# Parts of the queries and keys stored with 128 outer rows, the first group's values kept on chip, and the maxima begun earlier

**Profile.** One profiled execution on the slowest core, in us unless ns is written; L12 is line 12 of the kernel. 1 busy time (PEld: TensorE's weight loads), 2 busy tenths in 40 slices (PEclk: granted clock), 3 DMA queues, 4 the chain that ended last, 5 costly groups with the idle time before them and its releaser, 6 DMA issues. The chain is left out here.

```text
span 2386.1 us, 36457 instructions
## 1 busy us (share of the span) xinstructions
PE 2253.9 (94%) x13794; PEld 1257.7 (53%) x13794; DVE 1697.2 (71%) x2840; ACT 1449.7 (61%) x2833; POOL 223.6 (9%) x349
## 2 busy tenths in 40 slices
PE   4479999999999999999999999997999999999998
PEld 1244444444444444444444444433788888888886
DVE  0258899999889999799999889973534644643642
ACT  2123788877778877788877778886343343443442
POOL 2143100011100010100010100010000000000000
PEclk9788999999999999899999999999999999999999
DMA  6454200000700010110010400013101001100000
GB/s 236 135 201 158 75 13 13 13 23 25 259 28 20 20 36 25 57 38 20 20 33 28 163 10 6 6 58 110 45 19 35 28 7 35 33 11 26 9 9 10
DMA packets 72049, 125.01 MB, mean 52 GB/s; under 512 B 7809, under 2 KB 33153, under 8 KB 71681
## 3 DMA queue, kind: packets, MB, share of 16 engines
q1 hardware_dynamic: 62608, 107.91, 13.8%
q10 hardware_dynamic: 7248, 14.62, 1.7%
q0 software_dynamic: 2048, 0.56, 0.1%
HBM read 84.76 MB, written 51.90 MB: 57 GB/s over the span
## 5 line engine op out<-in xcount | busy, mean ns | idle before, releaser
L563 DVE TENSOR_REDUCE chunk_max<-psum 128x1 f32<-128x512 f32 (+3 forms) x2176 | 1311.5, 667 | 235.6 <-PE psum L386 130.6
L536 ACT ACTIVATE probs<-psum 128x512 f32<-128x512 f32 (+3 forms) x2304 | 1113.9, 598 | 308.1 <-PE psum L408 301.1
L408 PE MATMUL psum<-Qs,Ks 54*128 54x512 f32 (+3 forms) x2304 | 824.4, 448 | 1.8 <-ACT probs L536 0.3
L383 PE MATMUL psum<-Ks,Qs 52*128 52x512 f32 (+3 forms) x2304 | 756.3, 424 | 2.7 <-DVE chunk_max L563 0.5
L408 PEld LDWEIGHTS psum<-Qs,Ks 54*128 54x128 f32 x2304 | 378.9, 188 | 580.9 <-ACT probs L536 542.4
L425 PE MATMUL y_psum<-probs,Vs 128*32 128x512 f32 (+3 forms) x4608 | 583.8, 579 | 13.0 <-POOL probs L619 10.9
L383 PEld LDWEIGHTS psum<-Ks,Qs 52*128 52x128 f32 x2304 | 377.3, 189 | 71.4 <-DVE chunk_max L563 48.9
L873 PE MATMUL hid_psum<-hid_hi,Ks 128*128 128x512 f32 x1024 | 406.5, 397 | 0.0
L873 PE MATMUL hid_psum<-hid_lo,Ks 128*128 128x512 f32 x1024 | 404.5, 395 | 0.0
L1021 DVE TENSOR_TENSOR hid_lo<-full_f,hid_hi 128x512 fp32r<-128x512 f32 x192 | 134.8, 702 | 270.9 <-ACT hid_hi L941 269.8
L939 ACT ACTIVATE full_f<-hid_psum,scales 128x512 f32<-128x512 f32 x128 | 88.2, 689 | 311.5 <-PE hid_psum L873 287.1
(11 more groups left out here) (80 smaller groups left out, 1132.1 us busy)
## 6 DMA issues: line engine op xcount, KB each, us to landing
qk_rows_dram<-w_early SPq DMA_DIRECT2D x64, 256.0 KB
Ks<-qk_rows_dram SPq DMA_DIRECT2D x64, 136.0 KB
Vs<-v_ones_dram SPq DMA_DIRECT2D x32, 256.0 KB, 2.9
yT_dram<-acc ACTq DMA_DIRECT2D x32, 256.0 KB, 5.4
Ks<-ffn_w_copy_dram SPq DMA_DIRECT2D x16, 512.0 KB, 12.3
Qs<-qk_rows_dram SPq DMA_DIRECT2D x48, 144.0 KB
Ks<-qk_rows_dram SPq DMA_DIRECT2D x64, 80.0 KB
v_ones_dram<-acc SPq DMA_DIRECT2D x8, 512.0 KB, 3.6
```

What stands on the lines that cost most here:

```text
L383: mm = nc.tensor.matmul(psum[:, r % RINGS, at:at + w], Qs[rows, tb, slot, u * P:(u + 1) * P], Ks[rows, g % 2, c, slot, 0:w], start=True, s ...
L408: nc.tensor.matmul(psum[:, bank[e], 0:TB - skip], Ks[rows, g % 2, s // SUB, slot, (s % SUB) * P:(s % SUB + 1) * P], Qs[rows, tb, slot, ski ...
L536: nc.scalar.activation(probs[:, e % PSLOTS, 0:TB - skip], psum[:, bank[e], 0:TB - skip], ACT.Exp).then_inc(exp_done, 1)
L563: nc.vector.reduce_max(chunk_max[:, tb, half, slots[0]:slots[-1] + 1, u, c], psum[:, r % RINGS].rearrange("p (s k) -> p s k", s=len(slots) ...
```

**Old kernel.**

- time, median of 3: 2384.55 us
- the profiled execution: 2387.91 us, span 2386.1 us
- TensorE busy: 2253.9 us, 94% of the span
- VectorE busy: 1697.2 us, 71%
- ScalarE busy: 1449.7 us, 61%
- TensorE busy in 0 to 240 us: 156.7 us

**Task.**

```python
qkv = x @ W_attn + b_attn                      # x: 4096 x 256, float32
q, k, v = split(qkv, 3)                        # 16 heads of 16
att = einsum('bhtd,bhsd->bhts', q, k) / sqrt(16)
att = att + alibi_causal_mask                  # slope 2**-(h+1), causal
y = einsum('bhts,bhsd->bhtd', softmax(att), v)
x = layernorm(x + y @ W_proj + b_proj)
h = silu((x @ w1.T) * s1) * ((x @ w2.T) * s2)  # 256 -> 1024
h = gelu((h @ h1.T) * hs1); h = gelu((h @ h2.T) * hs2)   # exact gelu
x = layernorm(x + (h @ w3.T) * s3)             # 1024 -> 256
```

**Modification.** Parts go into a tensor of 512 rows per part, (part, channel, token), so that a unit is stored by one transfer whose outermost dimension has 128 rows. Queries and keys are loaded in pieces of 16 rows, one per half and part. Position rows have tensors of their own and, for the keys and for group 0's queries, are loaded ahead, the queries once and the keys once for each of two buffers. There are six slots for parts in place of four. Group 0's values are written on chip straight into the tile that the weighing reads, and only the other groups' go to DRAM. The units are put in another order, the near four tiles first, and 8 units in place of 16 stand ahead of the maxima; units that come after the last entry of the first list run behind it.

```diff
...
-PARTS = 3
+Q_PART = (0, 0, 1)
+K_PART = (0, 1, 0)
...
-CONST_DMAS = 3
+UNITS_FIRST = 8
+PART_SLOTS = 6
+CONST_DMAS = 3 + 2 * 2 + 2 * 2 * 2
...
-    first_units = [("qk", t, m) for t in range(NT) for m in (0, 2)]
-    units = first_units + [("v", t, half) for t in range(NT) for half in range(2)] + [
+    near, far = range(NT // 2), range(NT // 2, NT)
+    units = [("qk", t, m) for t in near for m in (0, 2)] + [("v", t, half) for t in near for half in range(2)] + [
+        ("qk", t, m) for t in far for m in (0, 2)] + [("v", t, half) for t in far for half in range(2)] + [
...
+    number = {unit: i for i, unit in enumerate(units)}
...
-    unit_after = {UNIT_EVERY * (i - len(first_units) + 1) - 1: i for i in range(len(first_units), UNITS)}
-    assert UNIT_EVERY * (UNITS - len(first_units)) <= len(ring_at[0][0])
+    unit_after = {UNIT_EVERY * (i - UNITS_FIRST + 1) - 1: i for i in range(UNITS_FIRST, UNITS)}
+    units_last = [i for r, i in unit_after.items() if r >= len(ring_at[0][0])]
...
-        parts = [shared.w_early[:, b].rearrange("p (c t) -> p c t", t=TB) for b in range(4)]
+        parts = [shared.w_early[:, b].rearrange("p (c t) -> p c t", t=TB) for b in range(PART_SLOTS)]
...
+        alibi_k_copied = sem("alibi_k_copied")
+        alibi_q_copied = sem("alibi_q_copied")
...
-        rows_of = dram["qk_rows"].rearrange("a (g s h) r (n t) -> a g h n r s t", s=2, h=2, t=TB)
+        part_rows = dram["parts"].rearrange("c (a g s h d) (n t) -> c a g h n d s t", a=2, s=2, h=2, d=D, t=TB)
...
                 at = HALF * half
-                src = rows_of[0, g, half, c]
-                queue.dma_start(Qs[at:at + ALIBI + 2 * D, c].bitcast(F32), src[0:ALIBI + 2 * D]).then_inc(q_loaded[c], DMA)
-                queue.dma_start(Qs[at + ALIBI + 2 * D:at + QK_ROWS, c].bitcast(F32), src[ALIBI:ALIBI + D]
-                                ).then_inc(q_loaded[c], DMA)
+                if g:
+                    src = dram["alibi_q_rows"].rearrange("(g s h) r (n t) -> g h n r s t", s=2, h=2, t=TB)
+                    queue.dma_start(Qs[at:at + ALIBI, c].bitcast(F32), src[g, half, c]).then_inc(q_loaded[c], DMA)
+                for n, part in enumerate(Q_PART):
+                    row = at + ALIBI + n * D
+                    queue.dma_start(Qs[row:row + D, c].bitcast(F32), part_rows[part, 0, g, half, c]).then_inc(q_loaded[c], DMA)
...
             for half in range(2):
-                at = HALF * half
-                src = rows_of[1, g, half, c]
-                sp.dma_start(Ks[at:at + ALIBI + D, g % 2, c].bitcast(F32), src[0:ALIBI + D]).then_inc(k_loaded[g % 2][c], DMA)
-                sp.dma_start(Ks[at + ALIBI + D:at + ROWS, g % 2, c].bitcast(F32), src[ALIBI:ALIBI + 2 * D + ONES]
-                             ).then_inc(k_loaded[g % 2][c], DMA)
+                for n, part in enumerate(K_PART):
+                    row = HALF * half + ALIBI + n * D
+                    sp.dma_start(Ks[row:row + D, g % 2, c].bitcast(F32), part_rows[part, 1, g, half, c]
+                                 ).then_inc(k_loaded[g % 2][c], DMA)
+        def load_k_constants(queue, p, loaded):
+            rows = dram["alibi_k_rows"].rearrange("r (n t) -> r n t", t=TB)
+            for at in (0, HALF):
+                for slot in range(2):
+                    queue.dma_start(Ks[at:at + ALIBI, p, :, slot].bitcast(F32), rows).then_inc(loaded, DMA)
+                    queue.dma_start(Ks[at + QK_ROWS:at + ROWS, p, :, slot].bitcast(F32), rows[2:4]).then_inc(loaded, DMA)
...
-        Q_DMAS, K_DMAS = 4, 4
-        def stored(queue, i):
-            queue.wait_ge(parts_stored[place[i] % 4], 2 * DMA * (place[i] // 4 + 1))
+        K_DMAS = 2 * len(K_PART)
+        def q_dmas(g):
+            return 2 * len(Q_PART) + 2 * (1 + len(Q_PART)) * g
+        def stored(queue, unit):
+            p = place[number[unit]]
+            queue.wait_ge(parts_stored[p % PART_SLOTS], DMA * (p // PART_SLOTS + 1))
...
             x_src = dram["xT"].rearrange("(k p) (n t) -> n p k t", p=P, t=TB)
-            part_dst = dram["qk_rows"][:, :, ALIBI:ALIBI + 2 * D].rearrange("a (b j) (c d) (n t) -> a b n c j d t",
-                                                                           j=P // D, d=D, t=TB)
+            part_dst = dram["parts"].rearrange("c (m p) (n t) -> n m p c t", p=P, t=TB)
             for k in range(KC):
...
             sp.dma_start(b_v, dram["b_v"]).then_inc(bias_loaded, DMA)
-            for t in range(1, NT):
+            for t in near[1:]:
                 sp.dma_start(x_at[t], x_src[t]).then_inc(x_loaded[t], DMA)
+            sp.wait_ge(alibi_k_copied, DMA)
+            load_k_constants(sp, 0, shared.const_loaded)
+            sp.wait_ge(alibi_q_copied, DMA)
+            near_alibi = dram["alibi_q_rows"].rearrange("(g s h) r (n t) -> g h s r n t", s=2, h=2, t=TB)
+            for half in range(2):
+                for slot in range(2):
+                    sp.dma_start(Qs[HALF * half:HALF * half + ALIBI, :, slot].bitcast(F32), near_alibi[0, half, slot]
+                                 ).then_inc(shared.const_loaded, DMA)
...
                 if kind == "qk":
-                    for c in range(2):
-                        sp.dma_start(part_dst[which // 2, which % 2, t, c], parts[place[i] % 4][:, c]
-                                     ).then_inc(parts_stored[place[i] % 4], DMA)
+                    slot = place[i] % PART_SLOTS
+                    sp.dma_start(part_dst[t, which], parts[slot].bitcast(F32)).then_inc(parts_stored[slot], DMA)
                 else:
                     at = SUB * t + 2 * which
-                    sp.dma_start(dram["v_ones"][:, at:at + 2], v_sb[place[i] % 2].rearrange("p s h x d -> p s (h x d)")
+                    sp.dma_start(dram["v_ones"][:, at:at + 2, 8 * D:], v_sb[place[i] % 2][:, :, 4:].rearrange("p s h x d -> p s (h x d)")
                                  ).then_inc(v_stored[place[i] % 2], DMA)
-            for i in range(len(first_units)):
-                _, t, m = units[i]
+            for i, (kind, t, which) in enumerate(units):
                 store_unit(i)
-                if m == 2 and t >= 1:
-                    if t == 1:
-                        sp.wait_ge(shared.alibi_copied, 3 * DMA)
-                    stored(sp, i - 2)
+                if (kind, t, which) == ("qk", 1, 2):
+                    for later in far:
+                        sp.dma_start(x_at[later], x_src[later]).then_inc(x_loaded[later], DMA)
+                if (kind, which) == ("qk", 2) and t not in (0, NT // 2):
+                    stored(sp, ("qk", t - 1, 2))
                     load_k(sp, 0, t - 1)
-            stored(sp, len(first_units) - 1)
-            load_k(sp, 0, NT - 1)
-            for i in range(len(first_units), UNITS):
-                kind, t, half = units[i]
-                store_unit(i)
-                if kind == "v" and half == 1 and t >= 1:
-                    for b in range(2):
-                        sp.wait_ge(v_stored[b], DMA * t)
-                    load_v(sp, 0, t - 1)
-                if kind == "qk" and units[i - 1][0] == "v":
-                    for b in range(2):
-                        sp.wait_ge(v_stored[b], DMA * NT)
-                    load_v(sp, 0, NT - 1)
-            for i in range(UNITS - 4, UNITS):
-                stored(sp, i)
+                if (kind, which) == ("v", 0) and t in (0, NT // 2):
+                    last = (near if t == 0 else far)[-1]
+                    stored(sp, ("qk", last, 2))
+                    load_k(sp, 0, last)
+            for b in range(PART_SLOTS):
+                sp.wait_ge(parts_stored[b], DMA * len(range(b, counts["qk"], PART_SLOTS)))
+            for b in range(2):
+                sp.wait_ge(v_stored[b], DMA * NT)
+            load_k_constants(sp, 1, shared.far_loaded)
             for c in range(NT):
...
+                    if k == 0:
+                        sp.wait_ge(alibi_q_copied, 2 * DMA)
...
-                    pe.wait_ge(q_loaded[tb], Q_DMAS * DMA * (g + 1))
+                    if g == 1:
+                        pe.wait_ge(shared.far_loaded, 2 * 2 * 2 * DMA)
+                    pe.wait_ge(q_loaded[tb], q_dmas(g) * DMA)
...
-                    pe.wait_ge(v_loaded[tb], DMA * (g + 1))
+                    if g:
+                        pe.wait_ge(v_loaded[tb], DMA * g)
+                    else:
+                        pe.wait_ge(unit_ready, number["v", tb, 1] + 1)
...
             pe.wait_ge(w_loaded, KC * DMA)
-            for i, (_, t, m) in enumerate(first_units):
-                if m == 0:
-                    pe.wait_ge(x_loaded[t], DMA)
+            for i in range(UNITS_FIRST):
                 unit(i)
...
                             unit(unit_after[r])
+                    for i in units_last:
+                        unit(i)
                     pe.wait_ge(unit_read, UNITS)
...
-            qk_rows = dram["qk_rows"]
```

(51 more changed lines are left out.)

**Effect.** Run time went down by 2.4%.

The changed kernel takes 2326.48 us (2321.69 to 2331.79, four runs) against 2384.9 us for the kernel before beside it: a ratio of 0.9755, interval 0.9728 to 0.9782. It is faster by 58.4 us; 2,316 us were forecast, in a range of 2,292 to 2,348 us.

The account below looks back on a forecast made before the run. The prediction took the first tenth to be bound by transfers and unit order; the first score at 45 + 110 + 5 = 160 us instead of some 230 us saves about 70 us, giving 2,316 us, range 2,292 to 2,348 us.

Parts of the forecast that it names:

- the start of the run is bound by transfers: First tenth of the run, before the first score: bound by transfers and the order of the units, not by an engine.
- the terms of the sum: Up to the first score: first entry near 45 us, 40 units among maxima about 110 us, plus 5: 160 us.
- the 70 us: Path to the first score: scores begin near 160 us instead of some 230 us, about 70 us less.
- added work: Before the first score: six loads each for keys and queries per tile instead of four, twelve of constants, mostly early or hidden.
- a stretch without stops: From 160 to 180 us in the kernel before: VectorE took 29 operations in 20 us, 0.69 us each.
- The start at 45 us: First maxima entry expected near 45 us, since the later x tiles are queued ahead of the first keys.
- The waits that the forecast read as causes: Before the first score: ScalarE loses 50.3 us to stores of parts and 56.2 us to stores of values.
- The gain stays: After the first score: the same work stands on a full TensorE, so the gain of about 70 us remains.

**Why the prediction was right, and where its reasons were not.**

**The total and the first score.** The forecast was 2,316 us, from a first score (the first matmul of the second pass) at 160 us. It came at 161.9 us and the kernel took 2326.48 us. That the start of the run is bound by transfers held, and so did the terms of the sum: the first maxima at 45 us (44.8 us), and 115 us from there to the first score (117.1 us), at 0.69 us for each of VectorE's maxima (144 of them from 60 to 160 us).

**The main cause was named wrongly.** The forecast gave the 70 us to three things: stores in one transfer of 128 outer rows with more slots, the earlier start of the maxima, and values kept on chip. It counted the loads in 16-row pieces as added work. The loads are the main cause. Before, each tile's keys came in with two transfers of 34 rows, and these ran on about 2 of the 16 DMA engines: a share of 0.13 and 49 to 51 GB/s while they ran alone, with two packets under way at a time. They stood in SyncE's queue ahead of the next stores. Cutting that one load of the kernel before into 32 and 2 rows, with all else as it was, brought the first score from 230.0 to 191.4 us and the time from 2396.06 to 2353.48 us (ratio 0.9822; the whole change has 0.9755, on another chip).

The Trainium skill ("DMA: Bandwidth & Descriptors", section "Why a DMA increments its semaphore by 16 and not by 1") says that a transfer is spread over the largest number of engines, 16 at most, that divides the slowest dimension of both its sides. By that rule 34 rows run on 2 engines, 8 rows on 8, and 16, 32 or 128 rows on 16. The trace agrees: two packets at a time for the 34-row loads (0.13 of 16 engines is 2.1 engines), mostly eight from 18 to 24 us with the 8-row stores put back, and mostly 16 or 17 in that stretch of the changed kernel with its 128-row stores. The cut to 32 rows took the stretches of two away, 17 of 110 before and one after it.

**Why the number came out all the same.** The sum does not use the causes. It takes the rate of the maxima from a stretch without stops and lets them run so from 45 us on; whatever took the stops away, it would give 160 us. The forecast saw only added work in the loads in shorter pieces, which did most of that, so it was luck that the change held them. The start at 45 us was right too, but its reason only in part: with the loads of the later x tiles moved behind the first keys, the first maxima started at 38.3 us, so those loads account for 6.5 us of TensorE's wait of 20.2 us for the keys.

**The parts, by the time of the first score.**

| kernel | first score, us |
|---|---|
| before | 230.0 |
| before, 34-row load cut into 32 and 2 rows | 191.4 |
| changed, with old order and old stores | 189.1 |
| changed, with old stores | 174.8 |
| changed, with old order | 173.9 |
| changed, with all values through DRAM | 162.8 |
| changed | 161.9 |

The shape of the loads of keys is worth 38.6 us, and order and stores together 27.2 us. That leaves about 2 us for all the rest (six slots, position rows loaded ahead, pieces of the queries, values on chip), a difference between two kernels, as no run took these parts one by one except the values (0.9 us). Stores with 8 outer rows put back into the changed kernel cost 12.9 us; the transfers moved 108 GB/s instead of 230 GB/s from 12 to 30 us. The old order cost 12.0 us. Before and changed were traced on one chip, the others on two more; the kernel with all values through DRAM, 0.9 us from the changed one, suggests that this mark moves little between chips.

**The waits that the forecast read as causes were for the most part effects.** ScalarE's 56.2 us for stores of values, 37.5 us of it in one wait, looked like a cost of the values' way through DRAM. With that way put back into the changed kernel the first score moved by 0.9 us; with the 34-row load cut in the old one the wait fell to 38.9 us with the values' way untouched. So 17.3 us of it were waits for the queue behind those loads. Of the other 38.9 us little seems to be the values' own: their way put back into the changed kernel raised this wait from 10.3 to 14.9 us. ScalarE's 50.3 us for stores of parts fell to 30.5 us by the cut alone, to one wait of 8.6 us in the changed kernel, and to one of 11.0 us there with the 8-row stores put back.

**"The gain stays" was not quite true.** From the first score to the end the kernel before took 2386.1 - 230.0 = 2156.1 us, the changed one in its profiled execution 2330.1 - 161.9 = 2168.2 us, with the same work on a TensorE that is busy nearly all the time. The granted clock is what differs. TensorE stood idle for 49 us of this stretch in both kernels, and ran 13,236 and 13,234 matmuls, so the 12.1 us more are time in which it was busy (length, then busy us by engine, clock, DMA share, GB/s; before, then changed):

```profile
230.00:2386.10 2156.10, 2106.88 (x13236) 1180.25 (x13234) 1603.43 (x2676) 1398.61 (x2752) 155.40 (x267) 0.98 0.12 38
161.90:2330.10 2168.20, 2119.20 (x13234) 1184.37 (x13234) 1602.69 (x2672) 1399.85 (x2752) 155.24 (x266) 0.97 0.12 39
```

For two stretches of the same work, first the changed kernel from 520 to 560 us, then the kernel before in the stretches that come about 60 us later:

```profile
520.00:540.00 20.00, 18.44 (x117) 7.90 (x117) 14.65 (x25) 11.22 (x30) 5.88 (x11) 0.79 0.50 161
540.00:560.00 20.00, 19.89 (x118) 8.47 (x122) 15.64 (x26) 13.95 (x32) 2.55 (x4) 0.78 0.99 325
```
```profile
580.00:600.00 20.00, 18.34 (x148) 8.79 (x146) 17.20 (x31) 12.86 (x34) 5.87 (x11) 1.00 0.27 81
600.00:620.00 20.00, 19.88 (x139) 8.32 (x137) 17.30 (x28) 16.25 (x38) 3.19 (x5) 1.00 1.03 351
```

TensorE's clock falls to the lower of its two levels, half speed, for part of the changed kernel's stretches, and stays at full speed in the other's. Summed over stretches of 20 us after the first score, the length times what the clock lacks of 1.00 is 43.9 us before and 61.5 us in the changed kernel, and the rest of the run took 12.1 us more. Its four executions spanned 2319.9 to 2330.1 us with mean clocks of 0.977 to 0.969, so much of this differs between executions of one kernel. Why the clock falls in one and not in the other was not settled.

**What to carry to other kernels.**

Look at the outermost count of every transfer, loads as well as stores: here one load of 34 rows, cut into 32 and 2, was worth 42.6 us of 2396 us. A DMA share that stays at a small fixed fraction (0.13 is 2 of 16 engines) while an in-order queue is full points at the transfer under way, and the waits of other engines for later transfers of that queue can be its effects: cutting that transfer alone shows how much of them. When a change has several parts, undo one at a time and read where a fixed event lands: here two parts that cost 12.0 and 12.9 us alone cost 27.2 us together, where the times of single runs are blurred by the clock.

**What was not expected of the hardware.**

- A transfer of 34 rows of 4 KB ran on about 2 of 16 DMA engines (share 0.13, 49 to 51 GB/s). In the kernel before, two of the four issues of these loads took 2.2 to 3.1 us each for five of the eight tiles; with the 34 rows cut into 32 and 2 the median issue took 0.3 us.
- After the first score eight executions with the same remaining work took 2154.6 to 2168.2 us, with TensorE idle for 48.4 to 49.5 us in each; the four longer than 2160 us lacked 53.4 to 61.5 us of full clock by the sum above, the four shorter ones 40.0 to 45.7 us.
